# SAGE layers of a graph network: the second layer's table moves to the buffer of the first layer's sums and is loaded block by block during the first layer

**Profile.** The page is one execution under the profiler, slowest core; times in us unless marked ns, Lnnn a source line. Parts: engine busy times, 40 slices in busy tenths (PEclk is TensorE's granted clock), DMA queues, the critical chain, the costliest instruction groups (busy, mean ns, idle before and its releaser), DMA issues. The chain is left out here.

```text
span 9233.0 us, 195497 instructions
## 1 busy us (share of the span) xinstructions
PE 5757.7 (62%) x50500; PEld 4044.8 (44%) x50501; DVE 4854.7 (53%) x14659; ACT 3088.5 (33%) x7540; POOL 5034.8 (55%) x4726
## 2 busy tenths in 40 slices
PE   3366666666666464555555555553588888488888
PEld 2344545545454224555555555542244444244444
DVE  5344444444444655555555555547555555355555
ACT  0111111111111113444444444441355555355555
POOL 1465655656564015555555555512566666476776
PEclk9855555565656575555555555555799999799999
DMA  3222222222222442222222222213344444344444
GB/s 94 43 46 61 46 60 46 46 60 46 60 46 64 132 113 42 41 42 41 42 41 42 41 42 41 42 19 81 89 112 112 111 111 107 96 110 111 110 112 101
DMA packets 622449, 647.36 MB, mean 70 GB/s; under 512 B 344046, under 2 KB 515780, under 8 KB 622015
## 3 DMA queue, kind: packets, MB, share of 16 engines
q0 software_dynamic: 193600, 384.69, 19.9%
q1 hardware_dynamic: 357129, 238.04, 9.0%
q10 hardware_dynamic: 71640, 23.81, 1.0%
HBM read 562.39 MB, written 83.23 MB: 70 GB/s over the span
## 5 line engine op out<-in xcount | busy, mean ns | idle before, releaser
L631 POOL DMA_INDIRECT rows<-t_gat,idx x3168 | 3081.2, 973 | 2284.5 <-issue 846.1
L651 POOL DMA_INDIRECT acc<-t_part,acc x1400 | 1783.2, 1274 | 797.3 <-issue 568.6
L1352 PE MATMUL psa<-rhs,rows 128*128 128x176 f32 (+1 forms) x6336 | 1793.5, 441 | 82.7 <-issue 66.7
L1175 ACT ACTIVATE acc<-psa 128x384 bf16<-128x384 f32 x3200 | 1348.9, 504 | 1170.7 <-PE psa L1426 717.7
L1352 PEld LDWEIGHTS psa<-rhs,rows 128*128 128x128 f32 x6336 | 1539.4, 318 | 210.7 <-issue 179.1
L1426 PE MATMUL psa<-den,rhs 125*32 125x384 bf16 x12800 | 909.2, 359 | 419.0 <-ACT acc L1175 276.4
L1080 ACT ACTIVATE oht<-psc 22x1024 bf16<-22x1024 bf16 x402 | 406.9, 1012 | 1921.3 <-remote 1535.5
L1323 PE MATMUL psc<-adw,oht 22*128 22x17 bf16 (+1 forms) x9648 | 319.5, 166 | 707.6 <-ACT oht L1080 705.4
L1426 PEld LDWEIGHTS psa<-den,rhs 125*32 125x32 bf16 x12800 | 296.0, 97 | 1024.6 <-ACT acc L1175 604.5
L1340 PE MATMUL psc<-oh,wgt 128*8 128x22 f32 (+1 forms) x6336 | 295.1, 207 | 634.5 <-ACT wgt L1086 384.0
L1323 PEld LDWEIGHTS psc<-adw,oht 22*128 22x128 bf16 x9648 | 284.7, 99 | 823.7 <-issue 820.4
(11 more groups left out here) (342 smaller groups left out, 7973.2 us busy)
## 6 DMA issues: line engine op xcount, KB each, us to landing
rows<-list_src SPq DMA_DIRECT2D x200, 500.0 KB
rows<-t_gat,idx POOLq DMA_INDIRECT x3168
acc<-y_d SPq DMA_DIRECT2D x50, 1000.0 KB, 5.0
y_d<-stg SPq DMA_DIRECT2D x100, 250.0 KB, 2.0
acc<-t_part,acc POOLq DMA_INDIRECT x1400
acc<-t_sage SPq DMA_DIRECT2D x300, 62.5 KB
adw<-win_d SPq DMA_DIRECT2D x820, 2.2 KB
adw<-win_d SPq DMA_DIRECT2D x788, 0.4 KB
```

The source lines that it names most:

```text
L631: eng.indirect_dma_start(rows[:, j, 0:spec["width"]], None, spec["table"], bass.IndirectOffsetOnAxis(ap=idx[:, j:j + 1], axis=0)).then_inc ...
L651: eng.indirect_dma_start(h_prow[u][:, t, :], None, t_parts[layer], bass.IndirectOffsetOnAxis(ap=h_idx[u][:, t:t + 1], axis=0)).then_inc(h_ ...
L1175: eng.activation(h_rows[:, g, :], psa[:, g % 4, 0:D3], ACT.Copy).then_inc(hyb["ev"], 1)
L1352: last = eng.matmul(sums(half, q, h), rows[:, slot * TH + j, 0:D], right, start=(j == 2 * q), stop=(j == 2 * q + 1))
```

**Starting point.**

- median of 3 executions: 9244.27 us (9239.15 to 9249.8)
- profiled execution, its own time: 9234.89 us
- its span in the trace: 9233.0 us
- PE / PEld / DVE / ACT / POOL busy over the span: 62% / 44% / 53% / 33% / 55%
- first layer's steps: about 6558 to 7853 us
- second layer's steps: about 7948 us to the end
- 6580 to 7840 us (1260 us): PE, DVE, ACT, POOL busy; DMA share: 1014.90, 722.76, 673.32, 873.62 us; 0.44
- 7880 to 7920 us (40 us): PE, DVE, ACT, POOL busy: 0, 0, 0, 5.46 us

**Task.**

```python
def _sage_conv(x, src, dst, Wl, Wr, b):
    msg = x[src]
    agg = segment_sum(msg, dst, num_segments=n)
    cnt = segment_sum(ones(E), dst, num_segments=n)
    agg = agg / maximum(cnt, 1.0)[:, None]
    return agg @ Wl.T + x @ Wr.T + b

def _bn_eval(x, gamma, beta, rmean, rvar):
    return (x - rmean) * (gamma / sqrt(rvar + 1e-5)) + beta

h = relu(_bn_eval(_sage_conv(x, src, dst, Wl0, Wr0, b0), g0, be0, rm0, rv0))
h = _bn_eval(_sage_conv(h, src, dst, Wl1, Wr1, b1), g1, be1, rm1, rv1)
out = _layernorm(x + h)
```

**Change tried.** The second layer changes the places of table and sums: the first layer keeps its table in `den` and its masked sums in `acc`, the second has its table in `acc` and its sums in `den`. The first layer reads its sums tile by tile, 125 columns of `acc` per step, and a block of the table takes 192 such columns. So SyncE now loads the second layer's table during the first layer's steps: from the fifth pair of steps on, one block of 125 nodes behind each pair of steps, four pairs after it (45 blocks), then ten blocks at step 100, and seven and two behind the last one. Each load waits for the reading of the sums that it overwrites (`at`) and for the stores of the rows that it reads (`h_out`). The four loads between the layers are gone. VectorE clears `sage_sums[layer]` (12,522 columns) where it cleared as many columns of `acc`.

```diff
+GROUP_LAG = 4
...
-        table1 = den[0:NP_, 0:KB * D3 // 2].bitcast(BF16).rearrange("p (k n) -> p k n", k=KB)
+        tables_in = [buf[0:NP_, 0:KB * D3 // 2].bitcast(BF16).rearrange("p (k n) -> p k n", k=KB) for buf in (den, acc)]
+        sage_sums = (acc[:, 0:NW], den[:, 0:NW])
...
         def acc_view(spec):
-            return acc8 if spec["heads"] == H else acc[:, 0:NW].rearrange("p (h n) -> p h n", h=1)
+            return acc8 if spec["heads"] == H else sage_sums[spec.get("layer", 0)].rearrange("p (h n) -> p h n", h=1)
...
+            def next_table_group(i):
+
+                eng.wait_ge(hyb["at"], i * 2 - 2 * GROUP_LAG + 4)
+                eng.sem_inc(alone, 1)
+                for u in range(2):
+                    eng.wait_ge(h_out[u], i * 16 - 16 * GROUP_LAG + 48 - 16 * u)
+                    eng.sem_inc(alone, 1)
+                rows_k = t_parts[1][ds(i * NP_ + (AHEAD - GROUP_LAG * NP_), NP_), :]
+                load(tables_in[1][:, ds(i - GROUP_LAG, 1), :].rearrange("p k n -> p (k n)"), rows_k)
+
+            def last_table_groups(k0, k1):
+
+                eng.wait_ge(hyb["at"], -(-k1 * D3 // (2 * NP_)) + 2)
+                for u in range(2):
+                    eng.wait_ge(h_out[u], 16 * k1 + 32 - 16 * u)
+                eng.sem_inc(alone, 1)
+                rows_k = t_parts[1][AHEAD + k0 * NP_:AHEAD + k1 * NP_, :]
+                load(tables_in[1][:, k0:k1, :], rows_k.rearrange("(k p) n -> p k n", p=NP_))
+
             for layer, spec in enumerate((S0, S1)):
-                for k in range(0, KB, KB // 4) if layer else ():
-                    rows_k = t_parts[layer][AHEAD + k * NP_:AHEAD + (k + KB // 4) * NP_, :]
-                    load(table1[:, k:k + KB // 4, :], rows_k.rearrange("(k p) n -> p k n", p=NP_))
                 sp_pass(eng, spec, regs, bases)
                 eng.wait_ge(sp_in, 16 * n_in[0])
                 phase_end(eng, 9 + 2 * layer)
-                by_step(eng, sp_step(eng, layer))
+                step = sp_step(eng, layer)
+                if layer:
+                    by_step(eng, step)
+                else:
+                    for t in range(2):
+                        step(0, t)
+                    with eng.Fori(1, GROUP_LAG) as i:
+                        for t in range(2):
+                            step(i * 2, t)
+                    with eng.Fori(GROUP_LAG, NT // 2 - 1) as i:
+                        for t in range(2):
+                            step(i * 2, t)
+                        next_table_group(i)
+                    looped = NT // 2 - 1 - GROUP_LAG
+                    n_in[0] += looped - 1
+                    for t in range(4):
+                        step(NT - 2, t)
+                        if t == 1:
+                            last_table_groups(looped, 55)
+                    last_table_groups(55, 62)
+                    last_table_groups(62, KB)
+                    eng.wait_ge(sp_in, 16 * n_in[0])
                 phase_end(eng, 10 + 2 * layer)
...
-                                      oh_src[u][:, g, q * SLOTS:(q + 1) * SLOTS], table1[:, 4 * g + q, :],
+                                      oh_src[u][:, g, q * SLOTS:(q + 1) * SLOTS], tables_in[layer][:, 4 * g + q, :],
...
-                tt(h_aT, psc[:, 0, 0:NP_], acc[:, ds((e + k) * NP_, NP_)], ALU.add).then_inc(hyb["at"], 1)
+                tt(h_aT, psc[:, 0, 0:NP_], sage_sums[layer][:, ds((e + k) * NP_, NP_)], ALU.add).then_inc(hyb["at"], 1)
...
-                clear_sums(NW)
+                link(eng.memset(sage_sums[layer], 0.0))
```

More of the change, by code:

```diff
@@ L385, in fin_parts @@
         def fin_parts(e, u, table):
-            return table1[:, ds((e + u) * TC, TC), :] if table else z_parts[u % 4]
+            return tables_in[0][:, ds((e + u) * TC, TC), :] if table else z_parts[u % 4]
         z_rest = rows_all[0:NP_, 2 * TC * D3:2 * TC * D3 + TC * D].rearrange("p (t n) -> p t n", t=TC)
@@ L549, in gnn_kernel @@
         G1 = dict(name="g1", slots=RING, unit=RING, step=1, table=t_gat1, width=ROW1, heads=1, weighted=True, parts=False, window=win1_d, k=K1, cols=N, count=True, dens=2, lists=True)
-        S0 = dict(name="s0", slots=2, unit=2, step=1, table=t_sage0, width=D, heads=1, weighted=False, parts=False, cols=N, count=False, rest=True)
-        S1 = dict(name="s1", slots=2, unit=2, step=1, table=t_sage1, width=D, heads=1, weighted=False, parts=False, cols=N, count=False, rest=True)
+        S0 = dict(name="s0", slots=2, unit=2, step=1, table=t_sage0, width=D, heads=1, weighted=False, parts=False, cols=N, count=False, rest=True, layer=0)
+        S1 = dict(name="s1", slots=2, unit=2, step=1, table=t_sage1, width=D, heads=1, weighted=False, parts=False, cols=N, count=False, rest=True, layer=1)
         def acc_view(spec):
-            return acc8 if spec["heads"] == H else acc[:, 0:NW].rearrange("p (h n) -> p h n", h=1)
+            return acc8 if spec["heads"] == H else sage_sums[spec.get("layer", 0)].rearrange("p (h n) -> p h n", h=1)
         def sums(half, q, h):
```

**Estimate beforehand.** It took the boundary between layers as bounded by SyncE's table loads, with TensorE, VectorE and GpSimd mostly idle. 9244.3 - 52.2 + 6 (2 loop, 4 tail) = 9198 us; it predicted 9199, range 9189 to 9215.

**Effect.** Run time stayed within half a per cent, up by 0.28%.

| | before | after |
|---|---|---|
| median of 17 executions | 9240.79 us (9231.74 to 9253.48) | 9267.91 us (9248.66 to 9280.78) |
| ratio to before, 95% interval | | 1.0028 (1.002 to 1.0035) |
| span of the profiled execution | 9233.0 us | 9250.0 us |

What follows compares the result with a forecast made beforehand.

Steps and rivals of the forecast that it cites:

- The boundary's gain: Boundary between the two layers: 87.45 us shrinks to 35.24, so 52.2 us go, 40.24 of issue and 12 of index-load queueing.
- The tail: End of the first layer: 9 blocks issued behind the last own-row load, and a later last store, charged 4 us.
- The loads in the loop: First layer's steps: 45 loop turns each issue one block, 0.63 us each on a mostly waiting queue, charged 2 us.
- The strongest other way: First layer: block loads between lists and gathers delay 45 step pairs 1.2 us each, 54 us, giving 9252; no separate chance.

**Why the prediction was wrong.**

The prediction was 9199 us and faster; measured were 9267.91 us against 9240.79 us, a ratio of 1.0028. The main cause is a collision between two engines, which the change tipped over. In each step of the first layer VectorE compares 2875 columns in 3.16 us to build the target one-hots, and a GpSimd gather that meets this comparison ends only some 0.8 us behind it; undisturbed it takes 0.95 us. Both engines start their part of a step at nearly the same distance each time. In every other step of the kernel before, the comparison began 1.21 us after the first gather, the second gather slipped through 0.04 us behind its start, and the third was held 2.75 us. In the changed kernel the distance is 1.19 us, the second gather is 0.06 us behind and is held 3.92 us. That is 1.17 us per two steps, and it made the first layer's gathers 49 us longer in sum (891.8 to 940.6 us). The steps of that layer got 58 us longer, 1303.3 to 1361.5 us; the other 9 us are longer pauses between gathers.

**The boundary's gain: right.** The prediction took 52.2 us from the boundary, 40.2 of issue and 12 of index loads that no longer queue behind the table. The traces show 87.5 us before and 35.2 us after, and the kernel with the same boundary but no block loads in the steps was faster by all of it: ratio 0.9944, 52 us.

**The tail: small, and not resolved.** The prediction charged 4 us for the blocks behind the loop and a later last store. From the end of SyncE's last own-row load to the end of the layer it took 16.8 us before and 20.8 us after, which looks like these 4 us. But two kernels without any block load there took 22.8 us (only the two buffers change places) and 22.2 us (the kernel before, its gathers started later), and from the last gather on the two traces differ by 0.7 us (15.7 and 16.5 us). In both traces the layer ends with the landing of its last store.

**The loads in the loop: the step that failed.** "Each of 45 loop turns issues one block; at 40.24 us for 64 blocks, 0.63 us each, on a queue that mostly waits. I charge 2 us in all." The first layer lost 58 us, 1.3 us for each turn, so this term is the one that was wrong, by some 56 us. The reasoning asked only whether SyncE's queue and the DMA engines had room. They had room enough: loads of one row in place of 125 lost as much (ratio 1.0040), so it isn't the traffic, and SyncE's three waits ahead of each load, kept without the load, lost nothing (ratio 0.9944), so it isn't SyncE's waiting. What wasn't asked is what a fixed distance between two other engines hangs on.

**The strongest other way: nearly the right size, for the wrong reason.** The prediction's main rival gave 1.2 us per pair of steps and 9252 us, because lists and gathers would be delayed behind the block loads. That the size came close is luck. VectorE did wait longer for its target lists, 59.5 us against 18.0 us over 1200 us of the first layer's steps. But with the loads kept and SyncE's three waits removed it waited 20.8 us and the ratio was still 1.0022, and with all of the change kept and the comparison moved it waited 81.2 us and the ratio was 0.9967.

**What shows the cause.** One semaphore increment on VectorE ahead of the comparison, 0.09 us, let the second gather pass again: with the whole change in place the ratio fell from 1.0028 to 0.9967, and the first layer's steps took 1328.6 us, near the 1323.7 us of the kernel that only changes the buffers. The mirror image, one increment on GpSimd ahead of the gathers in the kernel before (0.08 us), gave 3.85 us holds and a ratio of 1.0065 with no block load at all.

The Trainium skill has a rule for such a pair in "SBUF — State Buffer", section "Who interferes with whom": a VectorE instruction with two inputs in SBUF contends with a GpSimd instruction that reads SBUF, because its second input comes through a read port that the two engines share, and the first to issue blocks the other. The comparison has two SBUF inputs (`iota` and `acc` in its row), and the gathers read their indices from `acc`. The trace agrees with the blocking (2.75 to 3.93 us in place of 0.95 us), but not with the rule on who comes first: a gather 0.04 us behind the comparison's start passed. Nor does it agree with a probe that the page reports, in which `tensor_tensor`, which the comparison is, did not stall GpSimd's DMAs; for these gathers the measurement decides. In "DMA: Bandwidth & Descriptors", section "SWDGE vs HWDGE vs iDMA", the skill adds that GpSimd writes the descriptors of its DMAs into SBUF and is locked out there by VectorE's two-port modes; the first page gives `tensor_tensor` no such mode. Which port holds the gathers, no run here isolates.

**What stays open.** It isn't known why a DMA instruction in SyncE's loop moves the gathers by 0.02 us against VectorE; this is the first link of the cause, and no run explains it. All three kernels with such an instruction and otherwise unmoved engines show 1.19 us, and the three without it and unmoved (the kernel before, the one with only the buffers changed, and the one with the waits but no loads) show 1.21 us. The instructions of GpSimd and VectorE are the same in the kernels with and without the loads.

The second layer's 16 us is open as well, and no larger than what two executions of one kernel differ by. Held gathers got longer there too (of the 50 in the steps that build in `rows`, 17 took 3.5 us or more before and 34 after). But the kernel with the loads and without the waits had a second layer 13 us longer than the one in which only the buffers change places, while the gathers of that layer took 908.9 and 908.0 us in sum, and no run moved the two engines in that layer alone.

Open, too, is what part TensorE's clock has. Its mean in the first layer's steps was 0.91 of full speed before and 0.89 after; among the runs made later it was 0.90 where only the buffers change places and where the changed kernel has its comparison moved, and 0.88 in the kernel before with its gathers moved. So it fell without any block load as well, together with the loss; whether it adds to the loss isn't separated.

**What to carry to other kernels.**

Where two engines block each other and run at a fixed distance, compare the distances in the two traces, not only the waits: 0.02 us of it went with gathers that took 49 us more here. A step whose busy engine has a mean duration that changes though its instructions don't is the sign to look for, and one idle instruction on either engine is a cheap test. A hidden load is only as good as the loop that hides it, so measure the loop's period with the instruction alone before paying for the bytes.

**What the runs showed of the hardware that was not expected.**

- A gather that starts 0.03 to 0.04 us behind the start of VectorE's comparison passes in 0.95 us, and the comparison then takes 3.22 instead of 3.16 us (41 of 48 steps between 6600 and 7820 us before). One that starts 0.05 to 0.06 us behind is held until 0.8 us past the comparison's end. The edge is sharp: over the eight traces of this case and both layers, 223 gathers started 0 to 0.045 us behind the comparison and all passed; 289 started 0.045 to 0.150 us behind and all were held.
- What is lost by being caught depends on where: a gather right behind the start took 3.9 us, and one that started 1.29 us into the comparison 2.75 us. Moving the comparison by 0.09 us was worth a ratio of 0.006 (1.0028 to 0.9967).
- A DMA of one row in SyncE's loop moved the distance between the two other engines as much as one of 96 KB.
